# Graph network kernel, second layer: Vector's chain of maxima interleaved with other tiles' work, and two table copies issued later

### What does this kernel compute?

```python
# layer 2, the whole graph; D = 16 channels in, 16 out
w_m = (efeat @ W_msg + b_msg).reshape(E, 16, 16)
w_a = (efeat @ W_attn + b_attn).reshape(E, 16, 16)
h_src = feat[src][:, :, None]
e1, e2 = w_m * h_src, w_a * h_src
seg_max = segment_max(e2, dst)
ex = exp(e2 - seg_max[dst])
denom = segment_sum(ex, dst)
attn = ex / denom[dst]
ft = segment_sum(e1 * attn, dst)
return ft.sum(axis=1)          # then x = layernorm(x + ft)
```

### What was edited?

In stage A the two copies of the edge tables are issued by Scalar's queue at the end of its work, after the last search's gathers have landed, instead of first of all. In stage C, Vector's `maxima` is split into single steps. Weight products of the next tile (slots 0 to 3) and the second half of the last tile's products stand between the steps; the halves are subtracted and exponentiated in the order second, first; slots 4 to 7 follow. The second half's product is thus made one round later than before. Scalar masks slots 0 and 1 ahead of the exponentials and the others behind `corr`. Tensor weighs slots 4 and 5 ahead of the second `gap` matmul, and totals slots 4 and 5 behind it, then weighs 6 and 7, then totals 6 and 7. No operation is added, left out or resized.

```diff
@@ -467,10 +467,6 @@
 
             @block.scalar
             def _(act):
-                act.dma_start(tab8[G4:G4 + E, :].rearrange("(q e) c -> q (e c)", e=ROW8 // DE),
-                              ea8.rearrange("(q e) c -> q (e c)", e=ROW8 // DE)).then_inc(tables_in, 16)
-                act.dma_start(tab16[G4:G4 + E, :].rearrange("(q e) c -> q (e c)", e=ROW16 // D),
-                              ea16.rearrange("(q e) c -> q (e c)", e=ROW16 // D)).then_inc(tables_in, 16)
                 act.wait_ge(index_in, 16)
                 act.copy(words[:, :, 2], srci[:, :]).then_inc(src_put, 1)
                 act.wait_ge(inputs_in, 16 * (5 + 2 * LO + 4))
@@ -486,6 +482,12 @@
                         act.wait_ge(btab_out[(s // 2) % 2], 16 * (s // 4))
                     act.copy(bst[:, (s // 2) % 2, (s % 2) * 4:(s % 2) * 4 + 4, :].rearrange("p l c -> p (l c)"),
                              pb[:, (s // 2) % 2, s % 2, :]).then_inc(b_copied, 1)
+
+                act.wait_ge(near_in[(SEARCHES - 1) % NEAR], 16 * RN * ((SEARCHES - 1) // NEAR + 1))
+                act.dma_start(tab8[G4:G4 + E, :].rearrange("(q e) c -> q (e c)", e=ROW8 // DE),
+                              ea8.rearrange("(q e) c -> q (e c)", e=ROW8 // DE)).then_inc(tables_in, 16)
+                act.dma_start(tab16[G4:G4 + E, :].rearrange("(q e) c -> q (e c)", e=ROW16 // D),
+                              ea16.rearrange("(q e) c -> q (e c)", e=ROW16 // D)).then_inc(tables_in, 16)
 
 
         with ExitStack() as st:
@@ -1098,6 +1100,17 @@
                 act.wait_ge(primed, 1)
                 act.wait_ge(ps_zeroed, 1)
 
+                def mask_slots(at, lo, hi):
+                    n, b, r = at
+                    for i in range(lo, hi):
+                        if i % 2 == 0:
+                            act.wait_ge(w_used, 2 + H * n + i // 2 + 1)
+                        if i == 3:
+                            act.wait_ge(fourth_used, n + 1)
+                        s = work[:, b % 4, i, :, 0, :]
+
+                        act.activation(s, s, ACT.Identity, bias=word(b, MASKS + i)).then_inc(masked, 1)
+
                 def body(t, q):
                     last, now, ahead = tile(t, q, -1), tile(t, q, 0), tile(t, q, 1)
                     if ahead:
@@ -1121,24 +1134,18 @@
 
                         wait(act, w_made, J * (n - 1))
                         act.copy(et[:, b % 2, :, :], pt[0:KS, :, :]).then_inc(et_copied, 1)
+                    if ahead:
+                        mask_slots(ahead, 0, 2)
                     if now:
                         n, b, r = now
-                        for half in range(2):
-                            act.wait_ge(less, 2 * n + half + 1)
+                        for half in (1, 0):
+                            act.wait_ge(less, 2 * n + 2 - half)
                             s = work[:, b % 4, half * H:(half + 1) * H, :, 0, :]
                             act.activation(s, s, ACT.Exp).then_inc(exped, 1)
                         act.wait_ge(gap_done, n + 1)
                         act.activation(corr[:, b % 4, :], gap[:, :], ACT.Exp, bias=word(b, FORGET)).then_inc(corr_done, 1)
                     if ahead:
-                        n, b, r = ahead
-                        for i in range(J):
-                            if i % 2 == 0:
-                                act.wait_ge(w_used, 2 + H * n + i // 2 + 1)
-                            if i == 3:
-                                act.wait_ge(fourth_used, n + 1)
-                            s = work[:, b % 4, i, :, 0, :]
-
-                            act.activation(s, s, ACT.Identity, bias=word(b, MASKS + i)).then_inc(masked, 1)
+                        mask_slots(ahead, 2, J)
                     if last:
                         n, b, r = last
                         if isinstance(n, int) and n == NT - 1:
@@ -1194,25 +1201,25 @@
                         for i in range(J):
                             ins = pe.transpose(pt[0:KS, i, :], edge[:, b, i, 0:EW - 1].bitcast(BF16)[:, 0:KS], identb[:, :])
                         ins.then_inc(turned, 1)
+                    if ahead:
+                        weigh(ahead, 4)
+                        weigh(ahead, 5)
+                    if now:
+                        n, b, r = now
+                        pe.wait_ge(chain, MS * n + 5)
+                        pe.matmul(gap[:, :], nident[:, :], state[:, b % 4, 0:C], start=False, stop=True).then_inc(gap_done, 1)
                     if done:
                         n, b, r = done
                         pe.wait_ge(p_done, H * (n + 1))
                         pe.wait_ge(b_filled, n + 1)
                         total(done, 4)
                         total(done, 5)
-                        total(done, 6)
-                    if now:
-                        n, b, r = now
-                        pe.wait_ge(chain, MS * n + 5)
-                        pe.matmul(gap[:, :], nident[:, :], state[:, b % 4, 0:C], start=False, stop=True).then_inc(gap_done, 1)
-                    if ahead:
-                        weigh(ahead, 4)
-                        weigh(ahead, 5)
-                    if done:
-                        total(done, 7).then_inc(b_summed, 1)
                     if ahead:
                         weigh(ahead, 6)
                         weigh(ahead, 7)
+                    if done:
+                        total(done, 6)
+                        total(done, 7).then_inc(b_summed, 1)
                     if next_but_one:
                         pe.wait_ge(et_copied, next_but_one[0] + 1)
                         for i in range(4):
@@ -1247,32 +1254,42 @@
                     v.wait_ge(masked, J * n + J)
                     v.tensor_tensor(out(2, 4), s[:, 4:6], s[:, 6:8], ALU.max).then_inc(chain, 1)
 
-                def maxima(at):
+                def second_maxima(at):
 
                     n, b, r = at
                     both = top[:, 0:4, :].rearrange("p (g s) c -> p g s c", g=2)
-                    before, first, second = state[:, (b - 1) % 4, C:2 * C], state[:, b % 4, 0:C], state[:, b % 4, C:2 * C]
                     v.wait_ge(chain, MS * n + 1)
                     v.tensor_tensor(top[:, 4:6, :], both[:, :, 0, :], both[:, :, 1, :], ALU.max).then_inc(chain, 1)
+
+                def with_old(at):
+                    n, b, r = at
                     v.wait_ge(chain, MS * n + 2)
-                    v.scalar_tensor_tensor(out=top[:, 6, :], in0=before, scalar=word(b, FIRST_NEG),
+                    v.scalar_tensor_tensor(out=top[:, 6, :], in0=state[:, (b - 1) % 4, C:2 * C], scalar=word(b, FIRST_NEG),
                                            in1=top[:, 4, :], op0=ALU.add, op1=ALU.max).then_inc(chain, 1)
+
+                def most_of_second(at):
+                    n, b, r = at
                     wait(v, stored[b % 4], 32 * (2 * r + b // 4))
                     v.wait_ge(chain, MS * n + 3)
-                    v.scalar_tensor_tensor(out=second, in0=top[:, 6, :], scalar=word(b, SECOND_NEG),
+                    v.scalar_tensor_tensor(out=state[:, b % 4, C:2 * C], in0=top[:, 6, :], scalar=word(b, SECOND_NEG),
                                            in1=top[:, 5, :], op0=ALU.add, op1=ALU.max).then_inc(chain, 1)
+
+                def most_of_first(at):
+                    n, b, r = at
                     v.wait_ge(chain, MS * n + 4)
-                    v.scalar_tensor_tensor(out=first, in0=second, scalar=word(b, SECOND_NEG),
+                    v.scalar_tensor_tensor(out=state[:, b % 4, 0:C], in0=state[:, b % 4, C:2 * C], scalar=word(b, SECOND_NEG),
                                            in1=top[:, 6, :], op0=ALU.add, op1=ALU.max).then_inc(chain, 1)
-                    v.wait_ge(chain, MS * n + 5)
-                    for half, most in enumerate((first, second)):
-                        s = work[:, b % 4, half * H:(half + 1) * H, :, 0, :]
-                        v.tensor_tensor(s, s, channels(most).unsqueeze(1).to_broadcast([GP, H, D, D]),
-                                        ALU.subtract).then_inc(less, 1)
+
+                def less_most(at, half):
+                    n, b, r = at
+                    v.wait_ge(chain, MS * n + (5 if half == 0 else 4))
+                    s = work[:, b % 4, half * H:(half + 1) * H, :, 0, :]
+                    v.tensor_tensor(s, s, channels(state[:, b % 4, half * C:(half + 1) * C]).unsqueeze(1).to_broadcast([GP, H, D, D]),
+                                    ALU.subtract).then_inc(less, 1)
 
                 def products(at, half):
                     n, b, r = at
-                    v.wait_ge(exped, 2 * n + half + 1)
+                    v.wait_ge(exped, 2 * n + 2 - half)
                     w = work[:, b % 4, half * H:(half + 1) * H, :, :, :]
                     v.tensor_tensor(w[:, :, :, 1, :], w[:, :, :, 1, :], w[:, :, :, 0, :], ALU.mult).then_inc(p_done, 2)
 
@@ -1287,22 +1304,34 @@
                                     ALU.mult).then_inc(carried, 1)
 
```

(28 more changed lines are left out.)

### What does the profiler show before the change?

How to read it: one execution, slowest core, us unless ns; L and a number is a source line. 1 busy time by engine, 2 the same in 40 slices (tenths; PEclk the granted TensorE clock), 3 DMA queues, 4 the chain that set the end, 5 groups by cost and what they waited for, 6 DMA issues and landing times. The chain is left out here.

```text
span 5224.0 us, 72949 instructions
## 1 busy us (share of the span) xinstructions
PE 4375.0 (84%) x18335; PEld 2120.5 (41%) x18335; DVE 4730.2 (91%) x8209; ACT 3108.2 (59%) x8097; POOL 3389.1 (65%) x2967
## 2 busy tenths in 40 slices
PE   2069999999999999588888888888888888888880
PEld 1035555555555555333333333333333333333330
DVE  3279999999999998599999999999999999999987
ACT  1023333333333332288888888888888888888874
POOL 2557767777777763366676666666666666666635
PEclk8579999999999999599999999999999999999995
DMA  7212222222222221022222222222222222222214
GB/s 229 68 56 54 56 56 56 56 56 56 56 56 56 56 55 40 22 82 81 76 82 80 77 81 82 75 82 80 82 76 80 82 76 80 80 78 80 79 70 122
DMA packets 291719, 385.21 MB, mean 74 GB/s; under 512 B 126596, under 2 KB 214957, under 8 KB 290924
## 3 DMA queue, kind: packets, MB, share of 16 engines
q1 hardware_dynamic: 192617, 273.24, 14.9%
q0 software_dynamic: 98528, 91.37, 8.7%
q10 hardware_dynamic: 416, 19.20, 1.1%
HBM read 160.84 MB, written 241.80 MB: 77 GB/s over the span
## 5 line engine op out<-in xcount | busy, mean ns | idle before, releaser
L1092 POOL DMA_INDIRECT xg<-x1tab,edge x1712 | 1973.5, 1153 | 913.2 <-issue 490.7
L1172 PE MATMUL ps<-work,ident 128*128 128x512 f32 x3424 | 1741.0, 644 | 205.6 <-DVE work L1277 86.5
L837 PE MATMUL pagg<-ohh,stt 128*128 128x512 bf16 x5136 | 1729.8, 380 | 36.5 <-DVE ohh L749 29.8
L838 PE MATMUL pagg<-ohh,stt 128*128 128x270 bf16 x5136 | 1432.7, 279 | 4.4 <-issue 4.0
L1235 DVE TENSOR_TENSOR work<-pw,xg 128x1024 f32<-128x1024 f32 x856 | 912.7, 1087 | 177.1 <-PE pw L1166 134.5
L1172 PEld LDWEIGHTS ps<-work,ident 128*128 128x128 f32 x3424 | 663.5, 204 | 942.7 <-issue 816.2
L837 PEld LDWEIGHTS pagg<-ohh,stt 128*128 128x128 bf16 x5136 | 503.0, 98 | 711.2 <-DVE ohh L749 83.4
L626 POOL DMA_INDIRECT bg<-btab,mt x428 | 563.9, 1317 | 347.9 <-issue 299.5
L1141 ACT ACTIVATE work<-work,mt 128x256 f32<-128x256 f32 x1712 | 741.0, 499 | 66.3 <-DVE work L1235 50.6
L793 ACT CAST joined<-rest 128x256 bf16<-128x256 f32 x214 | 87.1, 407 | 1128.4 <-DVE rest L715 1100.6
L749 DVE TENSOR_SCALAR ohh<-iota_hi,hi 128x782 bf16<-128x782 f16 x1712 | 717.1, 439 | 0.0
(11 more groups left out here) (275 smaller groups left out, 4527.2 us busy)
## 6 DMA issues: line engine op xcount, KB each, us to landing
ssum<-state SPq DMA_DIRECT2D x214, 512.0 KB
smax<-state SPq DMA_DIRECT2D x214, 256.0 KB
etab<-joined SPq DMA_DIRECT2D x214, 204.0 KB
edge<-etab SPq DMA_DIRECT2D x214, 204.0 KB
xg<-x1tab,edge POOLq DMA_INDIRECT x1712
tab<-in_edge_attr_dram ACTq DMA_DIRECT2D x1, 12500.0 KB, 60.5
mt<-meta SPq DMA_DIRECT2D x428, 7.5 KB
bg<-btab,mt POOLq DMA_INDIRECT x428
```

Of the source, the lines that this page charges most:

```text
L837: pe.matmul(pagg[:, 0, :], w, ohh[:, h, i, 0:CUT], start=False, stop=False, skip_group_check=True)
L838: ins = pe.matmul(pagg[:, 1, 0:HI - CUT], w, ohh[:, h, i, CUT:HI], start=False, stop=False, skip_group_check=True)
L1092: g.indirect_dma_start(xg[:, b % 4, i, :], None, x1tab, bass.IndirectOffsetOnAxis(ap=edge[:, b, i, EW - 1:EW], axis=0)).then_inc(x_in[b % ...
L1172: return pe.matmul(ps[:, i // G4, :], ident[:, :], work[:, b % 4, i, :, :, :].rearrange("p i a o -> p (i a o)"), start=False, stop=i % G4 ...
```

### What were the times without the change?

| what | value |
|---|---|
| median of 3 runs | 5223.9 us |
| profiled execution | 5225.7 us, span 5224.0 us |
| busy over the span: Tensor, Vector, Scalar, GpSimd | 84%, 91%, 59%, 65% |
| first gather from `dst` starts | 74.19 us |
| first scatter of group descriptors starts, last one starts | 176.00 us, 238.03 us |
| mean granted clock of Tensor over the span | 0.928 |

### What was predicted before the run?

The prediction took Vector to bound layer 2. From 5224 us it took off 55 for the start and 107 for the joints, giving 5062, and a few us back for new waits: 5070 us, range 4990 to 5150.

### Faster or slower?

Run time went down by 4.4%.

The changed kernel takes 4990.99 us (median of 4 runs, 4987.39 to 4999.42), against 5220.9 us for the kernel before in the same comparison: ratio 0.9559, 95% interval 0.9539 to 0.9579, so 230 us or 4.4% faster. The profiled execution took 4999.42 us, span 4997.7 us.

A forecast was written before the change was run, and what follows sets the result against it.

The forecast's parts named there:

- The start, 55 us: Start of the kernel: with the copies issued after the gathers, the search starts nearly 60 us sooner; 55 us taken off.
- Vector as the bound of layer 2: Layer 2: Vector bounds it, busy 95.2 us of 100, against 86.2 for Tensor and 83.4 for Scalar.
- The joints, 0.5 us a tile or 107 us: Layer 2, Vector: four gaps between dependent steps go, one comes; 0.4 to 0.6 us a tile, 107 us over 214 tiles.
- a few us in all for new waits: Whole kernel: a few us given back for new waits, from the sum of 5062 us to 5070 us.
- That Vector's waits for Tensor would neither vanish nor grow much: Layer 2: Vector's waits, 0.63 us a tile, mostly for Tensor's weight product, neither vanish nor grow much.
- The other side, 5330 us: Layer 2: later second-half products delay Tensor's total, carry and Scalar's copies; 1.3 us a tile more, about 5330 us; slower 0.04.

### Why the forecast of 5070 us was on the right side and short by 79 us

**The start, 55 us: right.** The forecast was that the search would start nearly 60 us sooner and that the copies would fit under the scatters. The first gather of the search started at 17.62 us where it had started at 74.19. Moving the copies alone gave a ratio of 0.9886 (0.987 to 0.9903) on 5230 us, 51 to 68 us, and in the trace of the changed kernel the next stage starts 50.9 us sooner. A small store took 47 us to land while the copies ran, but under scatters that last longer.

**Vector as the bound of layer 2: right.** It was busy for 942.5 of 1000 us before and for 975.2 after, more than any other engine.

**The joints, 0.5 us a tile or 107 us: right in size by luck, wrong in cause.** A joint is the gap between a step of the chain of maxima and the next one, which depends on it; four were to go and one to come. The undisturbed tile went from 13.04 to 12.52 us, which is 111 us over 214 tiles. The joints themselves became shorter by 0.39 us net. But with the chain put together again (three of the four joints back) and all else as changed, the tile was 12.62 us, so that part of the interleaving is worth 0.10 us a tile. The joints were read rightly (0.52 us from start to start where one step depends on the other, 0.39 us where it doesn't; the three are 0.38 us), but 0.25 us of that was lost to a new wait: the chain ends later, so Tensor's matmul on the chain's result waits 1.34 us for it, its last total ends later, and the carry waits for that. The forecast had only a few us in all for new waits; 0.25 us a tile is 54 us. With this matmul moved behind two totals, so that the totals no longer wait for the chain, the undisturbed tile was 12.25 us. What made up for the lost 0.25 us is a part that the forecast didn't have. Before, the four weight products stood together and took 4.35 us. The first frees two banks, Tensor refills them in 0.60 us, and the third product started 0.19 us and the fourth 0.16 us later than behind a neighbour that holds nothing up; no idle time stands in the profile for either. Standing apart they take 4.00 us; moving the first two ahead of the chain, and nothing else, gave 12.79 us a tile and a ratio of 0.9832 (0.9816 to 0.9849).

**That Vector's waits for Tensor would neither vanish nor grow much: wrong, and the step that failed.** The forecast put no price on them, and they all but vanished. Vector's idle time ahead of the weight products fell from 47.1 to 8.7 us in 1000 us. These waits were not a lack of slack on the average; 37.1 of the 47.1 us were 27 waits, as many as the falls of Tensor's granted clock to 0.50 in that stretch, as one in which eight matmuls took 5.40 us in place of 3.70. Over the 1000 us the granted clock was 0.95 (0.97 in the 100 us whose busy shares the forecast used), and the forecast made nothing of it. Seven small matmuls put into the kernel before, in a place where Tensor waits 0.69 us in each tile, brought the granted clock to 1.00 and the mean tile from 13.49 to 13.07 us with the undisturbed tile unchanged, a ratio of 0.9832 (0.9815 to 0.9848). That is 80 to 97 us for this effect by itself. In the changed kernel the clock is 1.00 as well, and 0.15 us a tile of other disturbance remains in place of 0.45. The 0.30 us between are 64 us of the 79 that the forecast was short. The measured 4991 us lie at the very edge of the stated range of 4990 to 5150 us.

The Trainium skill, page "Perfetto Trace Analysis", section "Matmul Optimizations", says that the matmul engine scales its power with its use, so that matmuls should come back to back in batches. The kernel with the seven matmuls put in agrees: more matmuls in the waiting place, clock 0.95 to 1.00. The average busy share doesn't tell it here: Tensor was busy for 868 of 1000 us at 0.95 and for 846 us at 1.00.

**The main cause, outright.** Of 230 us, 51 come from the copies no longer standing ahead of the sample of destinations; 111 from a shorter undisturbed tile, for the most part because the two pairs of weight products stand apart and the refill of their banks is covered (0.35 us off the four products; done alone, it made the tile 0.25 us shorter), and only 0.10 us a tile because three of the chain's steps have other work behind them; and 64 (0.30 us times 214) from long tiles that no longer occur, above all those with a fall of Tensor's clock (0.42 us a tile when only the falls were taken away). The parts overlap, so they are not all worth that sum in another order. Tensor's new order is a condition: with it put back alone the tile was 13.63 us and the time 5207.9 us. Which part of the reordering ended the falls is not settled. From 2500 to 4600 us the kernel before has 56 and the changed one 3; there were 10 with the chain in a row, 4 with Tensor's old order, 27 when only two weight products had moved, and 30 when the matmul on the chain's result stood behind two totals.

**The other side, 5330 us, had a true mechanism.** The forecast's way to a slower kernel was that the later second half of the products delays Tensor's totals and, with them, the carry. With Tensor's old order the totals are late and the tile is 1.1 us longer, but what waits behind them is Vector's weight product (1.16 us each time), not the carry. With the new order the carry does wait, 0.25 us, but for totals that the chain of maxima holds up and not the late products.

### What carries over to other kernels?

Read the granted clock of a stretch beside the busy share of its engine, and compare the mean tile with the undisturbed one: what lies between them is a term of its own, and a forecast that sums instructions can't see it. Where a consumer frees buffers that a producer must refill, count the consumer's work between the freeing and the next use; here 0.60 us had to be covered, and moving two instructions did it. Where a second engine is nearly as long as the bound one, work out its tile as well: GpSimd's eight gathers take 12.1 us of the changed kernel's 12.52 us tile, and the reorder that made the tile 12.25 us made the kernel slower. A joint saved on the bound engine is worth its time only if no other engine hangs on the end of the chain that it stretches.

### What did the runs show of the hardware that was not expected?

- A chain of 256-element instructions on Vector, each waiting for the one before it, goes on every 0.52 us; an instruction that doesn't depend on the step starts 0.39 us after it. The Trainium skill, page "VectorE: DVE Perf Modes", section "The DRAIN you can't avoid", says that the semaphore after each of eight copies cost nothing extra. Here every step raises its semaphore in both kernels; what costs is to wait for the step just before, 0.13 us a step, and the measurement decides for this form.
- More work made the kernel 80 to 97 us faster, by way of Tensor's clock. In the changed kernel Tensor stands still for some 1.3 to 1.5 us in every tile (as from 3490.0 to 3491.5 us) and its clock stays at 1.00, while in the kernel before it fell in about every third tile, behind waits of 0.69 and 0.34 us that the other tiles have as well.
- GpSimd's row gathers took 1157 ns each in the kernel before, 1209 ns in the changed one and 1346 ns in the one with the 12.25 us tile (means, 2500 to 4600 us). The length of the tile alone doesn't set it: with Tensor's old order and a tile of 13.63 us they took 1300 ns. It has to do with Vector: the 87 gathers of the 12.25 us kernel during which Vector was busy for under a fifth of the time took 944 ns on the average and 947 at most, the others up to 2983. In the kernel before, the gathers over 1200 ns hardly overlap a weight product of Vector. No run changed this alone.
